# Attention in a layered graph kernel: products of a head pair with the values in one block, copies dealt anew

## What was changed

The products of a head pair with the values, half of them in an even step and half in the odd step after it, all stand in the even step. Before, VectorE copied kinds 0 and 2 and ScalarE kind 1 in every step; now ScalarE copies kind 0 in even steps, ahead of its exponentials, and kinds 1 and 2 in odd steps, behind them, and VectorE the others. "inv" passes from ScalarE to VectorE.

```diff
-        def taker(kind):
-            return "act" if kind in (1, "inv") else "dve"
+        def taker(h, kind):
+            if kind in ("inv", "out"):
+                return "dve"
+            return "act" if kind in ((0,), (1, 2))[h % 2] else "dve"
...
+                if h % 2 == 0:
+                    for n, kind in enumerate(kinds):
+                        act_turn(t, h, n, kind)
                 if not first(t) and h == 0:
                     exp_head(t - 1, HEADS - 1, t, h)
                 elif h >= 1 and not drain(t):
                     exp_head(t, h - 1, t, h)
-                for n, kind in enumerate(kinds):
-                    act_turn(t, h, n, kind)
+                if h % 2 == 1:
+                    for n, kind in enumerate(kinds):
+                        act_turn(t, h, n, kind)
...
             def dve_turn(t, h, n, kind):
-                if taker(kind) != "dve":
+                if taker(h, kind) != "dve":
                     return
                 v.wait_ge(a_tr, made(t, h, n))
                 bank = place(t, h, n) % 2
+                if kind == "inv":
+                    nc.vector.tensor_copy(inv_cols, cols(5 + bank)).then_inc(tr_dve, 1)
+                    return
...
-            def prob_v(t, c, half, step_t, step_h):
+            def prob_v(t, c, step_t, step_h):
...
-                for k in range(TILES // 2 * half, TILES // 2 * (half + 1)):
+                for k in range(TILES):
                     for i in range(2):
                         h = 2 * c + i
                         last = mm(psPV[DHEAD * i:DHEAD * (i + 1), c, :], vals[:, k, DHEAD * h:DHEAD * (h + 1)],
                                   probT[h % 4][:, k, :], start=k == 0, stop=k == TILES - 1)
-                if half == 1:
-                    last.then_inc(a_pv, 1)
+                last.then_inc(a_pv, 1)
...
-                if h < 4 and not first(t):
-                    prob_v(t - 1, (h + 4) // 2, h % 2, t, h)
-                elif h >= 4 and not drain(t):
-                    prob_v(t, (h - 4) // 2, h % 2, t, h)
+                if h in (0, 2) and not first(t):
+                    prob_v(t - 1, (h + 4) // 2, t, h)
+                elif h in (4, 6) and not drain(t):
+                    prob_v(t, (h - 4) // 2, t, h)
```

More of the change, by code:

```diff
@@ L439, in turns @@
             return lead + kinds
-        def taker(kind):
-            return "act" if kind in (1, "inv") else "dve"
+        def taker(h, kind):
+            if kind in ("inv", "out"):
+                return "dve"
+            return "act" if kind in ((0,), (1, 2))[h % 2] else "dve"
         def tile_takers(t):
-            return [taker(k) for h in range(HEADS) for k in turns(t, h)]
+            return [taker(h, k) for h in range(HEADS) for k in turns(t, h)]
         def place(t, h, n):
@@ L1095, in act_turn @@
             def act_turn(t, h, n, kind):
-                if taker(kind) != "act":
+                if taker(h, kind) != "act":
                     return
@@ L1099, in act_turn @@
                 bank = place(t, h, n) % 2
-                if kind == "inv":
-                    nc.scalar.copy(inv_cols, cols(5 + bank)).then_inc(tr_act, 1)
-                    return
                 if not (first(t) and h < 6):
@@ L1579, in dve_step @@
                 if not first(t) and h == 4:
-                    v.wait_ge(tr_act, taken(t, "act", place(t, 3, 1)))
+                    v.wait_ge(tr_dve, taken(t, "dve", place(t, 3, 1)))
                     v.wait_ge(a_pv, 4 * t)
@@ L2063, in pe_turn @@
                     last.then_inc(a_tr, 1)
-            def prob_v(t, c, half, step_t, step_h):
[L2068 to L2074, removed]
-                for k in range(TILES // 2 * half, TILES // 2 * (half + 1)):
+            def prob_v(t, c, step_t, step_h):
+                if first(t) and c == 0:
+                    pe.wait_ge(v_set, TILES + FREE)
+                for who, freed in (("act", tr_act), ("dve", tr_dve)):
+                    pe.wait_ge(freed, taken(step_t, who, place(step_t, step_h, 0)))
+                if c == 0 and not first(t):
+                    pe.wait_ge(a_norm, t)
+                for k in range(TILES):
                     for i in range(2):
```

## The program it belongs to

```python
scores = jnp.einsum('bhqd,bhkd->bhqk', q, k) / jnp.sqrt(jnp.float32(D_K))   # 8 heads, D_K = 64
attn = jax.nn.softmax(scores, axis=-1)                                      # over 1250 keys
out = jnp.einsum('bhqk,bhkd->bhqd', attn, v)
return out.transpose(0, 2, 1, 3).reshape(B, S, D_MODEL) @ wo                # then x + this
```

## Where the time went without the edit

| what | value |
|---|---|
| busy, whole span | PE 94%, DVE 64%, ACT 43% |
| stretch 862 to 893 us | PE busy 30.04 of 31.00 us, DVE 19.05, ACT 16.39, granted clock 1.00 |
| same point of two neighbouring tiles (transposes after the L1101 wait) | 870.62 and 904.11 us |
| one 512-column score piece in the chain, L2036 and L2037 | 0.22 us each |
| row maximum, L1549 | 1445 ns |
| copy of four blocks | DVE 679 ns, ACT 574 ns |
| copy of two blocks, DVE | 419 ns |

### Its profile

One profiled execution on the slowest core, in us unless ns is written; L12 is line 12 of the kernel. 1 busy time (PEld: TensorE's weight loads), 2 busy tenths in 40 slices (PEclk: granted clock), 3 DMA queues, 4 the chain that ended last, 5 costly groups with the idle time before them and its releaser, 6 DMA issues.

```text
span 1043.4 us, 21562 instructions
## 1 busy us (share of the span) xinstructions
PE 976.6 (94%) x7340; PEld 704.2 (67%) x7340; DVE 666.6 (64%) x1954; ACT 452.6 (43%) x1034; POOL 212.2 (20%) x357
## 2 busy tenths in 40 slices
PE   4999998989999999878999799999999999999997
PEld 2555565756666777678787555447778877878775
DVE  6999562599999999970232534217566666656563
ACT  5545310145555555552211333326555455554552
POOL 3111000145666666872000000000000000000000
PEclk9999999999999999998999899999999999999999
DMA  5600100000000000400000143100000000000000
GB/s 141 166 2 1 52 11 1 12 11 13 10 10 10 10 10 10 154 5 3 1 2 2 41 118 77 33 1 1 11 0 10 10 10 4 5 10 10 10 0 20
DMA packets 23404, 26.29 MB, mean 25 GB/s; under 512 B 7751, under 2 KB 14151, under 8 KB 23345
## 3 DMA queue, kind: packets, MB, share of 16 engines
q1 hardware_dynamic: 23345, 25.48, 8.7%
HBM read 19.06 MB, written 2.56 MB: 21 GB/s over the span
## 4 chain that ended last, share of the span: by engine, by line
PE 64%; DVE 23%; issue 5%; ACT 4%; DMA 1%; POOL 1%; DVEq 1%; SPq 0%; ACTq 0%; POOLq 0%
PE ps L1760 10%; PE ps L2078 8%; PE ps L2061 8%; PE ps L1986 7%; DVE i L1384 5%; PE ps L2036 4%; PE ps L1767 4%; PE ps L1780 4%; DVE work L1414 4%; DVE v L1382 4%; PE ps L2037 4%; PE ps L1656 3%; DVE z L1412 3%; PE ps L1667 3%; DVE work L1386 2%
## 5 line engine op out<-in xcount | busy, mean ns | idle before, releaser
L1091 ACT ACTIVATE adj<-ps,nmax 125x226 f32<-125x226 f32 (+3 forms) x160 | 123.7, 778 | 118.9 <-DVE nmax L1549 105.0
L2061 PE MATMUL ps<-ident,adj 125*125 125x125 f32 x800 | 129.0, 276 | 9.3 <-ACT adj L1101 8.6
L2061 PEld LDWEIGHTS ps<-ident,adj 125*125 125x125 f32 x800 | 117.7, 187 | 29.4 <-ACT adj L1101 12.3
L1549 DVE TENSOR_REDUCE nmax<-ps 125x1 f32<-125x1250 f32 x80 | 115.7, 1446 | 32.0 <-PE ps L2037 31.0
L812 POOL COPY adj<-rinv 125x512 f32<-125x512 f32 x10 | 6.2, 616 | 438.1 <-DVE rinv L1587 438.1
L1760 PE MATMUL ps<-wD,colB 128*125 128x512 f32 x200 | 91.2, 598 | 1.7 <-DVE colB L1582 0.9
L2036 PE MATMUL ps<-adj,regA 128*125 128x512 f16 (+2 forms) x240 | 84.8, 353 | 1.3 <-ACT adj L1091 1.2
L2037 PE MATMUL ps<-adj,regA 128*125 128x512 f16 (+2 forms) x240 | 81.0, 338 | 0.0
L1760 PEld LDWEIGHTS ps<-wD,colB 128*125 128x125 f32 x200 | 36.1, 187 | 44.7 <-issue 44.7
L1384 DVE FIND_INDEX8 i<-v,work 125x8 uint32<-125x256 f32 x160 | 64.0, 419 | 0.0
L1382 DVE MAX8 v<-work 125x8 f32<-125x256 f32 x160 | 55.3, 411 | 10.6 <-ACT work L932 10.6
(11 more groups left out here) (267 smaller groups left out, 2122.3 us busy)
## 6 DMA issues: line engine op xcount, KB each, us to landing
xres<-in_x SPq DMA_DIRECT2D x10, 250.0 KB
out_x<-adj SPq DMA_DIRECT2D x10, 250.0 KB
adj<-adj SPq DMA_DIRECT2D x8, 208.5 KB, 4.1
regA<-in_x SPq DMA_DIRECT2D x1, 1500.0 KB
wA<-in_Wl0T SPq DMA_DIRECT2D x1, 1024.0 KB, 13.2
wB<-in_Wr0T SPq DMA_DIRECT2D x1, 1024.0 KB, 18.5
wC<-in_Wl1T SPq DMA_DIRECT2D x1, 1024.0 KB, 16.1
wD<-in_Wr1T SPq DMA_DIRECT2D x1, 1024.0 KB, 18.5
```

Source lines behind the costliest of these rows:

```text
L1091: nc.scalar.activation(probs[h % 2][:, lo:hi], psScore(h % 2)[:, lo:hi], ACT.Exp, bias=nmax[0:ROWS, h:h + 1], accum_out=psum_p[0:ROWS, i, ...
L1549: nc.vector.tensor_reduce(nmax[0:ROWS, h:h + 1], psScore(h % 2), X, ALU.max, negate=True).then_inc(a_max, 1)
L2061: last = tr(psTP[bank][:, ROWS * (k - lo):ROWS * (k - lo + 1)], probs[h % 2][:, ROWS * k:ROWS * (k + 1)], idr)
```

## Measured

New time over old: 1.0049, so close to no change.

The changed kernel takes 1050.18 us (median of 6 runs, 1049.62 to 1052.49), against 1045.16 us for the kernel before on the same chip. The ratio is 1.0049, with a 95% interval of 1.0037 to 1.0061: 5 us slower, a small change but outside the noise, where 9 us less were forecast. The profiled execution has a span of 1048.1 us.

What follows compares the result with a forecast made beforehand. The prediction took TensorE to bound this stage, its steps following with almost no wait. Its terms, 10.4 + 8.6 - 10, gave 9 us less: 1035.5 us, range 1028 to 1043.

Steps and rivals of the forecast that it cites:

- fewer blocks of value products: TensorE entering and leaving blocks of value products: about 0.26 us each beyond the products, 80 blocks to 40, minus 10.4 us.
- the new wait: TensorE stalls before the third score piece in each of 40 even steps, 0.2 to 0.35 us, say 0.25: plus 10 us.
- "inv" copied by VectorE: Step 3: TensorE's wait for ScalarE's copy behind the exponentials goes, as on VectorE only the maximum precedes it: minus 8.6 us.
- Its own chain: ScalarE after kind 0's transposes in even steps: handover, copy, exponentials and 0.05, some 1.15 us, against TensorE's 0.87 us.
- that second chain: From the odd step's last scores: maximum 1.45 us and ScalarE's first part 0.50 us, with the third piece about 1.96 us after.
- The strongest way to be slower: Even steps: late exponentials or maximum enlarge the wait to 0.7 us, 28 us against 19 saved, 1053 us; slower had 0.08.

## Afterwards

### Why the prediction was wrong

**The measured cause.** TensorE makes the scores of a head in three pieces, and the third must wait until ScalarE has taken the first part of the previous head's exponentials. The change lost 5 us because it gave TensorE a new wait at this place in each even step, which costs 0.51 us and not the 0.25 us forecast. With the value products put back into halves and the new shares of the copies kept, the kernel took 1054.17 us. With the old shares and only the copy "inv" (the reciprocal sums as columns) moved to VectorE, it took 1034.65 us. The shares of the other copies and their place ahead of the exponentials thus cost 19.5 us by themselves. Taking the wait away in the changed kernel (copies behind the exponentials, maximum over half the keys) brought it from 1050.18 to 1032.08 us.

**The sum, term by term.** The forecast was 10.4 us less for fewer blocks of value products, 8.6 us less for "inv", and 10 us more for the new wait. (From 1044.19 us, 9 us less is 1035.2, where 1035.5 was written.) The runs make a path of the three:

| step | forecast | measured | from |
|---|---|---|---|
| "inv" copied by VectorE | -8.6 | -10.5 | 1045.19 to 1034.65 us |
| new shares, copy ahead of the exponentials | +10 | +19.5 | 1034.65 to 1054.17 us |
| products whole | -10.4 | -4.0 | 1054.17 to 1050.18 us |
| sum | -9 | +5.0 | |

**The step that failed most: the size of the new wait.** The prediction named the wait, its place and its makers, and took 0.2 to 0.35 us for each, "say 0.25". Its own chain of 1.15 us less TensorE's 0.87 us of work is 0.28 us, so it also rounded down. Two things were missing. First, the matmuls stood idle for 0.34 us on average (12.4 us in 36 waits). In step 6 the chain from the end of the transposes to the third piece is 1.21 us: 0.09 until the copy starts, where 0.04 had been taken, 0.47 until the exponentials start, and 0.65 until TensorE does, because the first exponentials release it only when the read of the row sum behind them is done (0.60 us after their start, where the exponentials alone are recorded with 0.51). Second, a wait costs more than its idle time. The third score piece of an even step, its low half included, took 0.20 us where nothing waited and 0.41 us after the wait (0.31 and 0.10). Its weight load of 0.13 us began only once the exponentials were done; where nothing waits, it lies under the matmul before. From the end of the transposes of kind 0 to the value products, step 6 took 1.85 us in the changed kernel and 1.33 us where ScalarE's copies stood behind the exponentials and nothing waited, which is 0.52 us. The Trainium skill, page "TensorE: Matmul & The Clock Gate", section "Step-by-step: what each phase is for", says that the next tile's weights load while this tile's matmul runs. The trace agrees: the loads stood idle for 0.55 us at that wait, the matmuls for 0.36.

**"inv" was worth more than the forecast, for the same reason.** The waits of the kernel before showed 8.6 us of idle matmuls behind ScalarE's copy of "inv", and the prediction took just that. With this copy on VectorE the tile became shorter by 1.21 us (33.48 to 32.27) and not by the 0.96 us of one wait, and the kernel by 10.5 us. There too the weight loads had waited longer (1.36 us at one of these waits) than the matmuls (0.96 us).

**Fewer blocks: the price was nearly right, the gain was given back.** The prediction took 0.26 us for entering and leaving each block, and 40 blocks fewer. Where no wait fell into it, a pair of steps with one whole block took 6.84 us (in the kernel with the short maximum), against 7.11 us with two halves in the kernel before: 0.27 us. Making the blocks whole nevertheless brought 4.0 us instead of 10.4. Three losses can be read in the traces, though no run took them away one by one. First, step 0 used to start behind a half block, and now the edge of the loop over tiles lies open there: the first score piece ends 0.26 us later than in step 2 (0.07 of issue, then 0.42 and 0.21 where 0.22 and 0.22 are usual). Second, the output projection in step 6 waits 0.2 us for ScalarE's copy of kind 1 of the odd step before, nine times. Third, leaving the half block that stood ahead of the projection seems to have cost next to nothing (the projection followed at once and took 3.63 us; without that block, but after its wait, it takes 3.70 us), so that taking this one away saves less than elsewhere. The Trainium skill, page "TensorEngine Tiling (Array Packing)", section "Key Properties", says that a change of tiling mode drains the engine. The trace agrees with its first scores after each block of 64-column products: 0.36 us where 0.22 us is usual.

**The maximum or the copy?** The prediction sized the wait by ScalarE's copy of kind 0, and for the maximum it had 1.45 and 0.50 us against 1.96 us of TensorE's work, which just fits. Measured, that second chain is 2.26 us long, handovers and the read of the row sum included, and the work is 1.99 us. In the changed kernel the copy comes last in steps 0, 2 and 6, and the maximum in step 4, where it ends at 874.89 and TensorE idles for 0.29 us. With ScalarE's copies put behind the exponentials the kernel took 1045.13 us, only 5 us less. The wait in step 6 was gone, since the output projection gives the maximum 3.7 us there: only the copy had made it. In steps 2 and 4 the maximum still made TensorE wait for 0.28 and 0.29 us. In step 0 the open edge of the loop hides most of the chain. Step 4 even became 0.39 us longer, because its last transposes now waited for VectorE's copy of kind 0, behind the maximum and the product with "inv". Whole blocks of products in even steps leave these chains nothing to hide under. The Trainium skill, page "PSUM — Partial Sum Buffer", section "Engine vs sequencer instructions", calls ScalarE's queue strictly first in, first out. The trace agrees: in step 6 of the changed kernel the maximum had ended at 882.17, but the exponentials started only at 886.13, behind a copy that waited until 885.66 for its transposes.

**The strongest way to be slower** was named as this same wait at 0.7 us, for 1053 us. It was 0.51 us, idle time and restart together, and the smaller gain from the blocks did the rest. Slower had been given a chance of 0.08 and faster 0.83, though the whole forecast gain of 9 us hung on a difference of a quarter of a microsecond, forty times over.

### What to carry to other kernels

A wait on a TensorE that is otherwise busy without a gap costs its idle time and the restart behind it: read the idle time of the weight loads beside that of the matmuls, since here 0.34 us of idle matmuls and 0.53 us of idle weight loads went with a cost of 0.51 us. Merging work into one step takes it from the next one, and that work may be what hid another engine's chain; compare the work of the bare step (1.99 us up to the wait) with the chain (2.26 us) before anything is counted as saved. Split a change of several parts: moving the copy "inv" off the engine that had it behind its exponentials was worth 10.5 us by itself, and the rest of the change lost 15.5 us.

### What the runs showed of the hardware that was not expected

- In the changed kernel, exponentials with a row sum released TensorE only with the read of the sum: 0.60 us from the start of the first part, where the exponentials themselves are recorded with 0.51 us.
- The third score piece (226 columns) after a wait took 0.41 us, without one 0.20 us, at a granted clock of 1.00 both times.
- In the changed kernel, without value products ahead of the loop's edge, the first score piece of a tile ended 0.26 us late. In the kernel before, with a half block ahead of it, it took the 0.36 us that it takes behind any half block.
